# The last 48 inner units of two experts on two halves of the TensorE array, and y rows in 4 KB pieces

### Which function is being tuned?

```python
xn = layernorm(x)                                  # x: 8 x 256 tokens x 256 features
# attention over xn with its own normalisation, q, k, v and o_proj, plus the residual
s = attention(xn)
# routed experts: E = 64 experts, I = 176 inner units, K = 6 of them for each token
probs = softmax(xn @ gate_w.T)
topk_w, topk_idx = top_k(probs, 6)
topk_w = topk_w / sum(topk_w)
h = silu(einsum('th,eih->tei', xn, experts_w1))    # 256 -> 176
y = einsum('tei,ehi->teh', h, experts_w2)          # 176 -> 256
routed = einsum('teh,te->th', y, combine)          # combine: topk_w at topk_idx
g = silu(routed + shared_expert(xn))
out = x + s * g
```

### What was edited?

The rest of up is now computed for two experts of a pair, one in each column half, over all 256 slots. The rest of down takes 48 rows of each expert in one row half of the array, into two different banks, with weights that are loaded once and not padded. TensorE, ScalarE and VectorE go pair by pair; `hid` has two sets of buffers, and tanh and the product that follows cover 512 columns (before: 384). The rows of y are laid out so that one partition's four rows of a pair lie together in memory; the slots are spread over partitions accordingly. The first round's gathers take their indices from `slot_token` itself, without the copy.

```diff
-        w2r_sb = [sb(f"w2r_sb{c}", [2, 2, H]) for c in range(2)]
+        w2r_sb = [sb(f"w2r_sb{c}", [H]) for c in range(2)]
...
-                rest = w2_rest[bass.ds(2 * p, 2), :, :].rearrange("o p d -> p o d")
-                sp.dma_start(w2r_sb[c][0:IR, :, 0, :], rest).then_inc(w2_in[c], 16)
-                sp.dma_start(w2r_sb[c][64:64 + IR, :, 1, :], rest).then_inc(w2_in[c], 16)
+                for i in range(2):
+                    sp.dma_start(w2r_sb[c][64 * i:64 * i + IR, :],
+                                 w2_rest[bass.ds(2 * p + i, 1), :, :].rearrange("o p d -> p (o d)")).then_inc(w2_in[c], 16)
...
-                rows = y_rows[bass.ds(2 * p * SLOTS, 2 * SLOTS), :].rearrange("(o t p) d -> p o t d", o=2, p=P)
-                sp.dma_start(rows, y_sb[c][:]).then_inc(y_stored[c], 16)
+                rows = y_rows[bass.ds(2 * p * SLOTS, 2 * SLOTS), :].rearrange("(p q) d -> p (q d)", p=P)
+                sp.dma_start(rows, y_sb[c].rearrange("p s i d -> p (s i d)")).then_inc(y_stored[c], 16)
...
-            pool.iota(expert_row[:], [[SLOTS, E]], base=0, channel_multiplier=0).then_inc(const_ready, 1)
+            pool.iota(expert_row[:], [[2 * SLOTS, E // 2], [1, 2]], base=0, channel_multiplier=0).then_inc(const_ready, 1)
...
+                if isinstance(r, int):
+                    for e in range(E):
+                        gather_x(e // 2 % 2, e % 2, e // 4, lambda h: slot_token[:, h, e:e + 1])
+                    return
...
-                act.activation(th[i][:], bank[2 + i][:, 0:3 * P], ACT.Tanh, scale=0.5).then_inc(th_ready[i], 1)
+            def hidden_tanh(n):
+                for i in range(2):
+                    act.wait_ge(up_done[i], n + 1)
+                    act.wait_ge(hid_ready[i], n)
+                    act.activation(th[i][:], bank[2 + i][:], ACT.Tanh, scale=0.5).then_inc(th_ready[i], 1)
...
+            def hidden(c, n):
+                for i in range(2):
+                    dve.wait_ge(th_ready[i], n + 1)
+                    if not isinstance(n, int) or n:
+                        dve.wait_ge(y_done[i], n - 1)
+                    dve.scalar_tensor_tensor(out=hid[c][i][:], in0=th[i][:], scalar=1.0, in1=bank[2 + i][:],
+                                             op0=ALU.add, op1=ALU.mult).then_inc(hid_ready[i], 1)
...
-                for k in range(HC):
-                    for h in range(2):
-                        ins = pe.matmul(bank[2 + i][64 * h:64 * h + IR, SLOTS:SLOTS + P], w1_sb[c][:, i, k, P:I],
-                                        xg_t[i][:, k, h * P:(h + 1) * P], start=k == 0, stop=k == HC - 1,
-                                        skip_group_check=True)
+                for k in range(HC):
+                    for i in range(2):
+                        ins = pe.matmul(bank[2 + i][64 * i:64 * i + IR, SLOTS:2 * SLOTS], w1_sb[c][:, i, k, P:I],
+                                        xg_t[i][:, k, :], start=k == 0, stop=k == HC - 1, skip_group_check=True)
...
-                    ins = pe.matmul(bank[4 + i][:, h * H:(h + 1) * H], hid[i][:, SLOTS:SLOTS + P], w2r_sb[c][:, i, h, :],
-                                    start=False, stop=True)
+                for h in range(2):
+                    for i in range(2):
+                        rest = slice(64 * i, 64 * i + IR)
+                        ins = pe.matmul(bank[4 + i][:, h * H:(h + 1) * H], hid[c][i][rest, SLOTS + h * P:SLOTS + (h + 1) * P],
+                                        w2r_sb[c][rest, :], start=False, stop=True, skip_group_check=True)
...
+                transpose_x(0, n0, m0)
+                up(0, n0, m0)
+                transpose_x(1, n0 + 1, m0)
...
+                def two(j):
+                    n, m = n0 + 2 * j, m0 + j
+                    up(1, n + 1, m)
+                    transpose_x(0, n + 2, m + 1)
+                    down(0, n, m)
+                    up(0, n + 2, m + 1)
+                    transpose_x(1, n + 3, m + 1)
+                    down(1, n + 1, m)
```

More of the change, by code:

```diff
@@ L94, in gated_moe_attention @@
         partition_a = sb("partition_a", [RA])
-        select_a = sb("select_a", [RA, RA], F16)
+        select_a = sb("select_a", [RA, RA // 2], F16)
         gb = sb("gb", [2, HC])
@@ L143, in gated_moe_attention @@
         lists = sb("lists", [P], F16)
-        spread = own[:].bitcast(F16).rearrange("p (g a b) -> p g a b", g=E // EG, a=RA)
+        spread = own[:].bitcast(F16).rearrange("p (q a b) -> p q a b", q=2 * E // EG, a=RA)
         slot_token = sb("slot_token", [2, E], U32)
@@ L184, in room @@
             return space[:, start:start + n]
-        y_sb = [room(0, 4 * H).rearrange("p (i s d) -> p i s d", i=2, s=2) for _ in range(2)]
+        y_sb = [room(0, 4 * H).rearrange("p (s i d) -> p s i d", i=2, s=2) for _ in range(2)]
         xg = [[room(0, 2 * H).rearrange("p (s d) -> p s d", s=2) for _ in range(2)] for _ in range(2)]
-        hid = [room(0, 3 * P) for _ in range(2)]
-        th = [room(0, 3 * P) for _ in range(2)]
+        th = [room(0, 2 * SLOTS) for _ in range(2)]
+        hid = [[room(0, 2 * SLOTS) for _ in range(2)]]
         xg_t = [room(0, HC * SLOTS).rearrange("p (c s) -> p c s", c=HC) for _ in range(2)]
+        hid.append([room(0, 2 * SLOTS) for _ in range(2)])
         used[0] = 0
@@ L232, in gated_moe_attention @@
         xg_t_done, xg_t_ready = [sems("xg_t_done0"), sems("xg_t_done1")], sems("xg_t_ready")
-        w1_in, w2_in, w2r_clear = sems("w1_in"), sems("w2_in"), sem("w2r_clear")
+        w1_in, w2_in = sems("w1_in"), sems("w2_in")
         up_done, th_ready, hid_ready, y_done, y_ready, y_stored = (sems(n) for n in ("up_done", "th_ready", "hid_ready", "y_done", "y_ready", "y_stored"))
@@ L326, in store_y @@
                     sp.wait_ge(y_ready[i], np)
-                rows = y_rows[bass.ds(2 * p * SLOTS, 2 * SLOTS), :].rearrange("(o t p) d -> p o t d", o=2, p=P)
-                sp.dma_start(rows, y_sb[c][:]).then_inc(y_stored[c], 16)
+                rows = y_rows[bass.ds(2 * p * SLOTS, 2 * SLOTS), :].rearrange("(p q) d -> p (q d)", p=P)
+                sp.dma_start(rows, y_sb[c].rearrange("p s i d -> p (s i d)")).then_inc(y_stored[c], 16)
             def first_weights(r):
-                sp.wait_ge(w2r_clear, 2)
                 for c in range(2):
@@ L336, in experts, with two @@
             def experts(r):
[L337 to L342, removed]
+                n0, last = r * (E // 2), E // 4 - 1
+                def two(j, more):
+                    load_w1(2 * j + 3, 1, n0 + 2 * j + 2)
+                    load_w2(2 * j + 2, 0, n0 + 2 * j + 1)
+                    store_y(2 * j, 0, n0 + 2 * j + 1)
+                    if more:
+                        load_w1(2 * j + 4, 0, n0 + 2 * j + 3)
+                    load_w2(2 * j + 3, 1, n0 + 2 * j + 2)
+                    store_y(2 * j + 1, 1, n0 + 2 * j + 2)
+                load_w1(2, 0, n0 + 1)
+                with sp.Fori(0, last - 1) as j:
+                    two(j, True)
+                two(last - 1, False)
                 for c in range(2):
@@ L396, in _ @@
             pool.iota(int_a[:, 0:P], [[RA, RA], [0, EG]], base=-BIG, channel_multiplier=0).then_inc(const_ready, 1)
-            pool.iota(rank_int[:, 0:P], [[1, RA], [0, EG]], base=0, channel_multiplier=0).then_inc(const_ready, 1)
+            pool.iota(rank_int[:, 0:P], [[1, 2], [2, RA // 2], [0, EG]], base=0, channel_multiplier=0).then_inc(const_ready, 1)
             pool.iota(int_a[:, P:P + NT], [[P, NT]], base=0, channel_multiplier=1).then_inc(const_ready, 1)
@@ L433, in _, with gather_x @@
             pool.memset(extra[:, 2:NT - 2, :], 0.0).then_inc(extra_clear, 1)
[L435 to L439, removed]
+            def gather_x(c, i, n, index):
                 pool.wait_ge(xg_t_done[c][i], n)
@@ L443, in gather_x, with indices_of @@
                     pool.indirect_dma_start(xg[c][i][:, h, :], None, xn_rows,
-                                            bass.IndirectOffsetOnAxis(ap=idx_sb[c][i][:, h:h + 1], axis=0)).then_inc(xg_in[c][i], 16)
+                                            bass.IndirectOffsetOnAxis(ap=index(h), axis=0)).then_inc(xg_in[c][i], 16)
+            def indices_of(e, c, i, n):
+                pool.wait_ge(xg_in[c][i], 32 * n)
+                pool.tensor_copy(idx_sb[c][i][:], slot_token[:, :, bass.ds(e, 1)].rearrange("p h o -> p (h o)")).then_inc(idx_ready[c][i], 1)
+                pool.wait_ge(idx_ready[c][i], n + 1 - E // 4)
             def experts(r):
@@ L449, in experts @@
                 pool.sem_inc(gathers_begun, 1)
-                def four(j):
+                if isinstance(r, int):
+                    for e in range(E):
+                        gather_x(e // 2 % 2, e % 2, e // 4, lambda h: slot_token[:, h, e:e + 1])
+                    return
+                with pool.Fori(0, E // 4) as j:
                     for c in range(2):
                         for i in range(2):
-                            gather_x(4 * j + 2 * c + i, c, i, r * (E // 4) + j)
```

(130 more changed lines are left out.)

### What does the profiler show before the change?

How to read it: one execution, slowest core, us unless ns; L and a number is a source line. 1 busy time by engine, 2 the same in 40 slices (tenths; PEclk the granted TensorE clock), 3 DMA queues, 4 the chain that set the end, 5 groups by cost and what they waited for, 6 DMA issues and landing times.

```text
span 468.2 us, 8583 instructions
## 1 busy us (share of the span) xinstructions
PE 400.5 (86%) x2385; PEld 324.8 (69%) x2385; DVE 282.0 (60%) x934; ACT 155.5 (33%) x308; POOL 263.2 (56%) x353
## 2 busy tenths in 40 slices
PE   0986679999999999999999999995999998899020
PEld 0975567777777777777877777774888877687010
DVE  6599961465555656475554545453189677668436
ACT  2658722222233222222332222234344433422000
POOL 4523326666555555555555555502777777777772
PEclk9997998999999999999999999999899999989655
DMA  8560003688878787787878787742333433433341
GB/s 274 206 196 12 2 24 94 214 251 259 261 235 267 237 264 236 245 263 232 264 233 276 225 262 246 212 132 70 110 95 92 124 112 89 123 109 101 107 121 59
DMA packets 59894, 81.13 MB, mean 173 GB/s; under 512 B 6656, under 2 KB 52448, under 8 KB 59872
## 3 DMA queue, kind: packets, MB, share of 16 engines
q1 hardware_dynamic: 48416, 50.38, 34.5%
q0 software_dynamic: 10752, 29.37, 21.4%
q10 hardware_dynamic: 704, 1.12, 0.7%
HBM read 59.87 MB, written 20.97 MB: 173 GB/s over the span
## 4 chain that ended last, share of the span: by engine, by line
PE 61%; POOL 13%; issue 11%; DVE 8%; DMA 4%; ACT 1%; POOLq 0%; DVEq 0%; ACTq 0%
PE bank L1176 12%; PE bank L1189 12%; PE bank L1190 12%; POOL space_a L502 12%; PE bank L1165 8%; PE bank L1179 8%; DMA space_a<-y_rows,yi_sb 2%; PE bank L1271 2%; DVE space_b L963 2%; PE bank L1112 2%; PE bank L1091 1%; DVE space_b L741 1%; DVE space_a L743 1%; PE bank L1122 1%; PE bank L1280 1%
## 5 line engine op out<-in xcount | busy, mean ns | idle before, releaser
L443 POOL DMA_INDIRECT space_a<-xn_rows,idx_sb x128 | 122.9, 960 | 97.2 <-PE bank L1165 61.0
L502 POOL DMA_INDIRECT space_a<-y_rows,yi_sb x96 | 101.1, 1054 | 33.9 <-issue 26.8
L577 ACT ACTIVATE space_a<-bank 128x384 f32<-128x384 f32 x64 | 31.4, 490 | 165.8 <-PE bank L1179 165.8
L795 DVE COPY space_a<-bank 128x512 f32<-128x512 f32 x64 | 44.2, 690 | 60.6 <-PE bank L1190 59.9
L1189 PE MATMUL bank<-w_sb,space_a 128*128 128x256 f32 x256 | 76.5, 381 | 0.0
L1190 PE MATMUL bank<-w2r_sb,space_a 128*128 128x256 f32 x256 | 76.2, 379 | 0.0
L1176 PE MATMUL bank<-space_a,w_sb 128*128 128x256 f32 x256 | 66.2, 381 | 0.7 <-issue 0.7
L788 DVE SCALAR_TENSOR_TENSOR space_a<-space_a,bank 128x384 f32<-128x384 f32 x64 | 35.3, 551 | 45.8 <-ACT space_a L577 43.2
L1176 PEld LDWEIGHTS bank<-space_a,w_sb 128*128 128x128 f32 x256 | 48.7, 191 | 7.4 <-issue 0.9
L1190 PEld LDWEIGHTS bank<-w2r_sb,space_a 128*128 128x128 f32 x256 | 48.7, 190 | 6.5
L963 DVE SCALAR_TENSOR_TENSOR space_b<-space_a,wk_sb,space_b 128x256 f32<-128x256 f32 x92 | 38.6, 478 | 15.9 <-DMA space_a<-y_rows,yi_sb 15.8
(11 more groups left out here) (146 smaller groups left out, 494.1 us busy)
## 6 DMA issues: line engine op xcount, KB each, us to landing
y_rows<-space_a SPq DMA_DIRECT2D x32, 512.0 KB, 4.2
w_sb<-in_w_t SPq DMA_DIRECT2D x32, 352.0 KB, 4.8
w_sb<-in_w_main SPq DMA_DIRECT2D x32, 256.0 KB, 2.9
w2r_sb<-in_w_rest SPq DMA_DIRECT2D x64, 96.0 KB, 3.2
x_all<-in_x_rows SPq DMA_DIRECT2D x4, 512.0 KB, 9.1
xn_rows<-xn_all SPq DMA_DIRECT2D x4, 512.0 KB, 3.1
space_a<-xn_rows,idx_sb POOLq DMA_INDIRECT x128, 3.9
out_rows<-space_b SPq DMA_DIRECT2D x8, 256.0 KB, 2.2
```

Source lines behind the costliest of these rows:

```text
L443: pool.indirect_dma_start(xg[c][i][:, h, :], None, xn_rows, bass.IndirectOffsetOnAxis(ap=idx_sb[c][i][:, h:h + 1], axis=0)).then_inc(xg_in ...
L502: pool.indirect_dma_start(yg[i][:, s, k, :], None, y_rows, bass.IndirectOffsetOnAxis(ap=yi_sb[i][:, s, k:k + 1], axis=0)).then_inc(yg_in[i ...
L795: dve.tensor_copy(y_sb[c][:, i, :, :].rearrange("p s d -> p (s d)"), bank[4 + i][:]).then_inc(y_ready[i], 1)
```

### How fast was the old version?

| | |
|---|---|
| time, median of 3 runs | 469.71 us (469.02 to 470.55) |
| span of the profiled execution | 468.2 us |
| TensorE matmul busy | 400.5 us (86%) |
| VectorE busy | 282.0 us (60%) |
| GpSimd busy | 263.2 us (56%) |
| ScalarE busy | 155.5 us (33%) |
| DMA packets, bytes | 59894, 81.13 MB |

### What happened to the run time?

New time over old: 0.953, so faster.

| | before | after |
|---|---|---|
| time, median of 4 runs each | 470.13 us | 447.35 us |
| ratio, 95% interval | | 0.953, 0.950 to 0.956 |
| span of the profiled execution | 468.2 us | 446.2 us |
| period of a pair of experts, from the chain | 7.50 us | 6.74 us |
| end of the last product of the experts, from the chain | 316.0 us | 293.0 us |

The kernel became 22.8 us faster; 28 us had been predicted. The chain of waits of the kernel after answers to the earlier trace rows (start us, length us, engine, line, instructions). L1218 is the main part of down, L1223 its rest, L1203 and L1206 are up and its rest, L1192 the transposes.

A forecast was written before the change was run, and what follows sets the result against it. The prediction took TensorE's work to set the pace of the routed experts. From 469.7 us it took off 29 and added 2 for 442.7, then 442 us with earlier first gathers; range 433 to 458 us.

The forecast's parts named there:

- TensorE sets the pace: Routed experts: TensorE, busy all 180 us between 120 and 300 us, never waits, so none of the 29 us saving is hidden.
- If the row halves overlap: Rest of down, two experts' 48 rows in two row halves: eight passes 0.86 to 1.1 us against 1.72, about 0.7 saved.
- The rest of up saves 0.2 us: Rest of up: sixteen short passes (1.14 us a pair) become eight long ones, 0.86 to 1.0, about 0.2 us saved.
- Sum: 0.9 us a pair: Routed experts: estimated total saving of 0.9 us a pair, 29 us over 32 pairs.
- About 2 us lost at the ends: Working by pairs: one more transpose and up at the start, one more copy at the end, about 2 us added.
- the earlier gathers: Start of the experts: earlier first gathers may give back a little, taking 442.7 to 442 us.
- VectorE and DMA have enough room: Experts' pairs: new period of 6.6 us leaves room for DMA and VectorE, 4.2 us a pair plus about 0.3.
- The strongest way to a slower kernel: Experts: row halves run serially, winning only 6 us; TensorE waits half a microsecond a pair, losing 16: 480 us; slower 0.07.

### Why was the prediction right, and which of its terms were mis-sized?

The main cause of the gain: TensorE set the pace of the 64 routed experts, and a pair of them went from 7.50 to 6.74 us. Over 32 pairs that is 24 us; 22.8 us were measured, as one to two microseconds are given back at the start and the end. Two things made it. The rest of down (48 of 176 inner units) for two experts now runs side by side in the two row halves of the array: with that alone undone the kernel took 461.7 us instead of 447.4, 14 us more, and with one of the two experts' rests of down left out altogether it still took 447.4 us. And doing up and transposes for two experts at once makes two costly changes of the array's shape fewer (from the full array to column halves, and back): 0.29 us a pair, 9 us by the period; the kernel with the row halves undone, which keeps this part, was 7.4 us faster than the one before.

Point by point:

- **TensorE sets the pace, so all that it saves shows in the time.** Right. It was busy in all of the 160 us from 120 to 280 us, before and after the change.
- **If the row halves overlap, the rest of down falls by about 0.7 us a pair.** The mechanism was right; the rest itself fell by 0.66, from 1.72 to 1.06 us. The term was mis-sized all the same, and this is the step that failed: it stopped at the rest. The next product pays too. Up went from 1.72 to 1.92 us because it follows row-half passes; with full-array passes before it, it took 1.73 us. Net, the row halves give 0.47 us a pair. Predicted 22 us, measured 14 to 15.
- **The rest of up saves 0.2 us, as long passes overlap better than short ones.** The reason was wrong. Eight passes of 128 columns took 0.57 us and eight of 256 took 1.00: 0.43 and 0.86 us for the passes, and 0.14 us for entering the column halves in both. Passes overlapped in full already; what was saved, 0.14 us a pair, is one entry instead of two. The prediction had read the 0.07 us for a short pass as imperfect overlap, where it was a fixed cost spread over eight.
- **Nothing was said of the transposes**, and they saved 0.16 us a pair for the same reason: 0.59 us for four and 1.02 for eight is 0.108 us each and 0.16 once, and with the rest of up put ahead of up, so that they follow full-array products, that 0.16 was gone (0.87 us for eight).
- **Sum: 0.9 us a pair predicted, 0.76 measured**: 0.66 + 0.14 + 0.16 saved, less 0.20 in up. Over 32 pairs the difference of 0.14 us is 4.5 us of the 5.35 us between the forecast 442 and 447.35 us.
- **About 2 us lost at the ends, for one more transpose and up at the start and one more copy at the end.** The size was near: of the 24.2 us by the period, 23.0 are seen where the experts end (316.0 to 293.0 us), and the stages behind take 153.2 us instead of 152.2. At the start much of it is a wait: by pairs, TensorE sits idle 1.6 us for the second expert's rows before the first up, which begins at 73.3 us instead of 71.8. The first gather started at the same time with and without the copy of its indices (65.66 and 65.67 us), so the earlier gathers, put at 0.7 us, earned nothing.
- **VectorE and DMA have enough room.** Right. VectorE's work in a pair stayed at 4.2 us (4.5 was feared). With y stored in 1 KB pieces again the kernel took 448.4 us (447.6 to 449.3, against 446.5 to 448.2 for the change) and the DMA share rose only from 0.82 to 0.86, so the larger pieces, a good part of the change's code, brought no gain clear of the scatter.

The strongest way to a slower kernel, 480 us, was that the row halves run one after the other and TensorE waits half a microsecond a pair. Neither came about: the halves overlap, and TensorE did not wait between 120 and 280 us.

The Trainium skill, "TensorEngine Tiling (Array Packing)", Tiling Modes, Key Properties, says that a change of the tiling mode, as against a change of tile, drains the engine. By that rule each of the four changes in a pair costs; the trace agrees, with 0.14 us on entering column halves, 0.16 on leaving them for transposes, 0.20 on entering row halves and 0.19 on leaving them for up. Two more changes a pair, with the same products in another order, made it 13 us slower.

### What carries over to other kernels?

Short contractions of two independent products can share the array by row halves, and the second was then free here; but count how often the array's shape changes, at 0.14 to 0.20 us each here, and group products of one shape. The order alone can decide it: with the same passes one order took 447 us, another 461 us. When a group's time does not scale with the length of its passes, split it into a fixed part and a part for each pass (two group sizes suffice) before blaming the overlap.

### What did the runs show of the hardware?

- A pass over 48 rows costs what one over 128 does (0.216 us for 256 float32 columns): four alone in one row half took 1.06 us with 0.20 for their entry, as did eight in two halves.
- The two row halves do not wait for each other in program order. With both products of the first half ahead of those of the second, the passes still started by twos 13 ns apart (7 ns when they alternate), the first expert's last pass, fourth in the program, started seventh in all 32 pairs, and the kernel took 448.3 against 447.4 us. The Trainium skill, "TensorE: Matmul & The Clock Gate", What overlaps and what doesn't (under The mechanism), says that products start and end strictly in program order; taken so, at best two of the four products could have run together, and the kernel would have taken 461 us or more, an estimate from the 0.216 us of a pass. The measurement decides against it for products in different row halves.
- In the column halves too, two passes of 256 columns, one in each half, take the 0.216 us of a single one: eight took 1.00 us, 0.14 of it for the entry.
- At each change of the array's shape in the experts' stretch 0.33 to 0.40 us pass without a weight load (0.18 in the kernel before, on leaving column halves), and groups of the same shape follow one another without such a pause. With the same four passes of down, the pause was there behind the row halves (1.06 us) and not behind the transposes (0.87 us). What TensorE does in this time is not shown.
